# A mixture-of-experts kernel: the second product of a tile woven in quarters into the next tile's first product

### Which function is being tuned?

```python
def _L0_ffn_ref(x, W_gate, W1, b1, W2, b2):
    gate = jnp.einsum('bsd,de->bse', x, W_gate)
    kth = jax.lax.top_k(gate, K)[0][..., -1:]
    mask = jax.nn.softmax(jnp.where(gate >= kth, gate, -jnp.inf), axis=-1)
    h = jax.nn.relu(jnp.einsum('bsd,edh->bseh', x, W1) + b1)
    y = jnp.einsum('bseh,ehd->bsed', h, W2) + b2
    return (y * mask[..., None]).mean(axis=-2)
...
    h = h + _L0_ffn_ref(_layernorm(h, axis=-1), ...)
    return h
```

### Which lines change?

TensorE no longer does a tile's two products one after the other. In one step it does the second product of the tile before and the first product of this tile in quarters, in the fixed order given in `step`; this goes on across the border of two experts. The loop over experts is unrolled. In each expert the raising of the next expert's weights follows the step of the expert's first tile, and TensorE waits for w_low at the same place. The token's number and weights travel in a load of their own (meta), the number as an integer; y is released in halves, the biases of all experts are loaded once, and the weights of a ninth expert are no longer loaded and split. The core of the diff, mostly added lines:

```diff
-        xe = sb("xe", [P, SUB, ROW])
+        xe = sb("xe", [P, SUB, D])
+        meta = sb("meta", [P, 2, SUB, 1 + E])
+        meta_rows = meta[:].rearrange("p k s c -> p (k s) c")
+        ids = sb("ids", [P, SUB], I32)
+        wcol = sb("wcol", [P, SUB])
         xh, xl = sb("xh", [P, DC, TILE], F32R), sb("xl", [P, DC, TILE], F32R)
...
+        zero = sb("zero", [P, D])
+        b2_s = sb("b2_s", [P, E, D])
...
+        def steps_of_expert(eng, e, step):
+            t0, t1 = tiles_of(eng, e)
+            full = full_of(eng, e)
+            with eng.If(full > t0 + 1):
+                with eng.Fori(t0 + 1, full) as t:
+                    step(t, e, SUB, e, SUB)
+            last = e + 1 == E
+            with eng.If(t1 > full):
+                step(full, e, 1, e, SUB)
+                step(t1, None if last else e + 1, SUB, e, 1)
+            with eng.Else():
+                step(t1, None if last else e + 1, SUB, e, SUB)
+            return t0
...
+            load(0, 0, 0)
+            sp.dma_start(b2_s[:], b2.partition_broadcast(P)).then_inc(b2_in, 16)
+            for e in range(E):
+                t0, t1 = tiles_of(sp, e)
+                if e:
+                    load(t0, e, t0)
+                if e + 1 < E:
+                    sp.wait_ge(w_low, 2 * e + 2)
+                    sp.dma_start(w1raw[:], w1_v[e + 1]).then_inc(w_raw, 16)
+                    sp.dma_start(w2raw[:], w2_v[e + 1]).then_inc(w_raw, 16)
+                with sp.If(t1 > t0 + 1):
+                    with sp.Fori(t0 + 1, t1) as t:
+                        load(t, e, t0)
...
+            def scatter(t):
+                slot = (t % 2) * SUB
+                pool.wait_ge(meta_in, 16 * t + 16)
                 for s in range(SUB):
+                    pool.wait_ge(added, 16 * (SUB * t + s + 1))
+                    pool.sem_inc(y_free, 1)
+                    if s == 0:
+                        nc.gpsimd.tensor_copy(ids[:], meta_rows[:, ds(slot, SUB), 0].bitcast(I32)
+                                              ).then_inc(ids_ready, 1)
+                        pool.wait_ge(ids_ready, t + 2)
+                    pool.wait_ge(y_ready, SUB * t + s + 1)
+                    waited(pool, pool_waited)
                     nc.gpsimd.indirect_dma_start(
-                        out=out, out_offset=bass.IndirectOffsetOnAxis(ap=meta_i[:, s:s + 1], axis=0),
+                        out=out, out_offset=bass.IndirectOffsetOnAxis(ap=ids[:, s:s + 1], axis=0),
                         in_=y[:, s, :], in_offset=None, bounds_check=TOKENS + DUMP - 1, oob_is_err=True,
                         compute_op=ALU.add).then_inc(added, 16)
-                    pool.wait_ge(added, 16 * (SUB * t + s + 1))
-                    pool.sem_inc(y_free, 1)
-                scatter_ids(t + 2)
-            each_expert(pool, tile, behind_first=split_next)
+            for e in range(E):
+                t0, t1 = tiles_of(pool, e)
+                if e + 1 < E:
+                    pool.wait_ge(w_high, 2 * e + 4)
+                    split_low(nc.gpsimd, (e + 1) % 2)
+                with pool.Fori(t0, t1) as t:
+                    scatter(t)
+            pool.wait_ge(added, 16 * (SUB * t1 + 1))
+            waited(pool, pool_waited)
...
+            def step(t, e1, n1, e2, n2):
+                if e1 is not None:
+                    relu(t, e1, 0, n1)
+                    relu(t, e1, 1, n1)
+                if e2 is not None:
+                    act.wait_ge(wcol_ready, t + 1)
+                    for s in range(n2):
+                        act.wait_ge(s2_done, SUB * t + s + 1)
+                        nc.scalar.activation(y1[:, s, :], bank_y[s][:, D:2 * D], ACT.Copy,
+                                             scale=wcol[:, s:s + 1]).then_inc(y1_ready, SUB // n2)
+                if e1 is not None:
+                    relu(t, e1, 2, n1)
+                    act.wait_ge(s1_done, 4 * t + 4)
+                    high_x(t + 1)
+                    relu(t, e1, 3, n1)
...
+            high_x(0)
+            step(0, 0, SUB, None, SUB)
+            for e in range(E):
+                if e + 1 < E:
+                    act.wait_ge(w_raw, 32 * e + 64)
+                    nc.scalar.copy(w2hl[(e + 1) % 2][:, :, 0:D], w2raw[:]).then_inc(w_high, 1)
+                steps_of_expert(act, e, step)
...
+            def hidden(t, q, subs):
+                v, n = slice(2 * q, 2 * q + 2), P * subs
+                dve.wait_ge(hid_ready, HC * t + 2 * q + 2)
+                nc.vector.tensor_copy(hh[:, v, 0:n], hid[:, v, 0:n]).then_inc(hh_ready, 1)
+                dve.wait_ge(hh_ready, HC // 2 * t + q + 1)
+                nc.vector.tensor_tensor(hl[:, v, 0:n], hid[:, v, 0:n], hh[:, v, 0:n].bitcast(F32),
+                                        ALU.subtract).then_inc(hl_ready, 1)
+            def step(t, e1, n1, e2, n2):
+                if e1 is not None:
+                    hidden(t, 0, n1)
+                    hidden(t, 1, n1)
+                if e2 is not None:
+                    for s in range(n2):
+                        dve.wait_ge(y1_ready, SUB * t + s + 1)
+                        nc.vector.scalar_tensor_tensor(y2[:, s, :], bank_y[s][:, 0:D], wcol[:, s:s + 1],
+                                                       y1[:, s, :], ALU.mult, ALU.add).then_inc(y2_ready, SUB // n2)
+                if e1 is not None:
+                    hidden(t, 2, n1)
+                if e2 is not None:
+                    for s in range(n2):
+                        dve.wait_ge(y2_ready, SUB * t + s + 1)
+                        dve.wait_ge(y_free, SUB * t + s + 1)
+                        nc.vector.scalar_tensor_tensor(y[:, s, :], b2_s[:, e2, :], wcol[:, s:s + 1],
+                                                       y2[:, s, :], ALU.mult, ALU.add).then_inc(y_ready, SUB // n2)
+                if e1 is not None:
+                    low_x(t + 1)
+                    hidden(t, 3, n1)
+                    if e2 is not None:
+                        dve.wait_ge(y_ready, SUB * t)
+                    slot = (t % 2) * SUB
+                    dve.wait_ge(meta_in, 16 * t + 16)
+                    waited(dve, dve_waited)
+                    nc.vector.tensor_copy(wcol[:], meta_rows[:, ds(slot, SUB), 1 + e1]).then_inc(wcol_ready, 1)
+            dve.sem_inc(wcol_ready, 1)
+            dve.sem_inc(y2_ready, SUB)
+            dve.sem_inc(hl_ready, HC // 2)
+            dve.wait_ge(b2_in, 16)
+            low_x(0)
+            step(0, 0, SUB, None, SUB)
+            for e in range(E):
+                if e + 1 < E:
+                    dve.wait_ge(w_raw, 32 * e + 64)
+                    nc.vector.tensor_copy(w1h[(e + 1) % 2][:], w1raw[:]).then_inc(w_high, 1)
+                steps_of_expert(dve, e, step)
...
+            def second_product(t, e, q, subs):
+                k = e % 2
+                if q == 0:
+                    pe.wait_ge(y2_ready, SUB * t)
+                pe.wait_ge(hl_ready, HC // 2 * t + q + 1)
                 for s in range(subs):
+                    for c in (2 * q, 2 * q + 1):
                         nc.tensor.matmul(bank_y[s][:], hh[:, c, P * s:P * s + P], w2hl[k][:, c, :],
                                          start=(c == 0), stop=False)
                         last = nc.tensor.matmul(bank_y[s][:, 0:D], hl[:, c, P * s:P * s + P], w2hl[k][:, c, 0:D],
                                                 start=False, stop=(c == HC - 1))
+                    if q == 3:
+                        last.then_inc(s2_done, SUB // subs)
+            def step(t, e1, n1, e2, n2):
+                order = ((2, 0), (2, 1), (1, 0), (2, 2), (1, 1), (2, 3), (1, 2), (0, 0), (1, 3))
+                for product, q in order:
+                    if product == 2 and e2 is not None:
+                        second_product(t, e2, q, n2)
+                    if product == 1 and e1 is not None:
+                        first_product(t, e1, q, n1)
+                    if product == 0 and e1 is not None:
+                        transpose(t + 1)
+            pe.sem_inc(s2_done, SUB)
+            pe.wait_ge(w_low, 2)
+            transpose(0)
+            step(0, 0, SUB, None, SUB)
+            for e in range(E):
+                if e + 1 < E:
+                    pe.wait_ge(w_low, 2 * e + 4)
+                steps_of_expert(pe, e, step)
```

More of the change, by code:

```diff
@@ L100, in build @@
         b1_s = sb("b1_s", [P, E * HC])
-        b2_s = sb("b2_s", [P, 2, D])
         (w_raw, w_high, w_low, b1_in, b2_in) = sems(common, "w_raw", "w_high", "w_low", "b1_in", "b2_in")
@@ L110, in build @@
         attention(nc, sb, sems, ps, cst, ident, table, lists, out, out_steps, txt, xp, tok_wt, tok_b, pos,
-                  pack_a, pack_qk, pack_b, alphas, w1_v, w2_v, b1t, b2, consts, w1h, w1l, w2hl, w1raw, w2raw,
-                  b1_s, b2_s, w_raw, w_high, b1_in, b2_in, split_low)
+                  pack_a, pack_qk, pack_b, alphas, w1_v, w2_v, b1t, consts, w1h, w1l, w2hl, w1raw, w2raw,
```

(212 more changed lines are left out.)

5 lines of the change are left out of this document (removed).

### Where does the old version spend its time?

The page is one execution under the profiler, slowest core; times in us unless marked ns, Lnnn a source line. Parts: engine busy times, 40 slices in busy tenths (PEclk is TensorE's granted clock), DMA queues, the critical chain, the costliest instruction groups (busy, mean ns, idle before and its releaser), DMA issues.

```text
span 1029.1 us, 19313 instructions
## 1 busy us (share of the span) xinstructions
PE 873.9 (85%) x5628; PEld 772.2 (75%) x5629; DVE 611.4 (59%) x1383; ACT 382.2 (37%) x895; POOL 450.9 (44%) x442
## 2 busy tenths in 40 slices
PE   5889798989705799889979997996999799899892
PEld 4767566667604798779869997985998689799792
DVE  5677767676332755655575567547555755656652
ACT  2433446363211433424423353442344234244241
POOL 2643655656560533542363345336333623533532
PEclk9989899999656999989989999998999899899896
DMA  9800222323253135224223422342252152143221
GB/s 359 326 21 22 79 105 74 120 78 111 81 152 108 28 49 126 38 41 124 47 36 52 123 41 41 89 81 36 47 127 43 26 137 38 31 128 47 36 47 20
DMA packets 53723, 85.26 MB, mean 83 GB/s; under 512 B 5312, under 2 KB 45248, under 8 KB 52928
## 3 DMA queue, kind: packets, MB, share of 16 engines
q1 hardware_dynamic: 32608, 56.72, 16.7%
q0 software_dynamic: 19584, 26.67, 15.2%
q10 hardware_dynamic: 1504, 1.56, 0.6%
HBM read 49.67 MB, written 35.25 MB: 83 GB/s over the span
## 4 chain that ended last, share of the span: by engine, by line
PE 27%; DMA 22%; issue 9%; DVE 7%; POOLq 1%; POOL 1%; ACT 1%; DVEq 1%; SPq 0%; ACTq 0%
DMA out<-y,meta_i 22%; PE bank L1244 11%; PE bank L1233 10%; PE bank L1246 5%; DVE y L1195 3%; DVE hh L1174 3%; DVE hl L1179 1%; PE bank L1214 1%; POOL meta_w L1074 1%; ACT y L1141 1%; DMA xe<-expert_lists 0%; POOLq L1001 0%; DVEq L1022 0%; POOLq L1101 0%; POOL meta_i L1079 0%
## 5 line engine op out<-in xcount | busy, mean ns | idle before, releaser
L1244 PE MATMUL bank<-w2hl,hh 128*128 128x512 f32 x800 | 306.9, 421 | 54.4 <-DVE hl L1179 52.6
L1096 POOL DMA_INDIRECT out<-y,meta_i x104 | 176.8, 1700 | 193.4 <-DMA out<-y,meta_i 168.5
L1233 PE MATMUL bank<-xh,w1h 128*128 128x256 f32 (+1 forms) x832 | 235.3, 283 | 4.3 <-issue 2.7
L1233 PE MATMUL bank<-xl,w1h 128*128 128x256 f32 (+1 forms) x832 | 235.9, 283 | 0.0
L1233 PE MATMUL bank<-xh,w1l 128*128 128x256 f32 (+1 forms) x832 | 234.9, 282 | 0.0
L1244 PEld LDWEIGHTS bank<-w2hl,hh 128*128 128x128 f32 x800 | 159.3, 199 | 100.2 <-DVE hl L1179 66.1
L1246 PE MATMUL bank<-w2hl,hl 128*128 128x256 f32 x800 | 231.5, 289 | 0.0
L1132 ACT ACTIVATE hid<-bank,b_s 128x256 f32<-128x256 f32 (+1 forms) x416 | 170.1, 463 | 140.5 <-PE bank L1233 135.9
L1233 PEld LDWEIGHTS bank<-xh,w1h 128*128 128x128 f32 x832 | 158.2, 190 | 7.9 <-issue 6.0
L1179 DVE TENSOR_TENSOR hl<-hid,hh 128x512 fp32r<-128x512 f32 (+1 forms) x208 | 156.7, 754 | 7.2
L1246 PEld LDWEIGHTS bank<-w2hl,hl 128*128 128x128 f32 x800 | 159.4, 199 | 0.0
(11 more groups left out here) (152 smaller groups left out, 1114.4 us busy)
## 6 DMA issues: line engine op xcount, KB each, us to landing
xe<-expert_lists SPq DMA_DIRECT2D x53, 265.0 KB, 2.9
w1raw<-in_w SPq DMA_DIRECT2D x9, 1024.0 KB, 5.6
w2raw<-in_w SPq DMA_DIRECT2D x9, 1024.0 KB, 8.8
px<-in_xp SPq DMA_DIRECT2D x4, 1536.0 KB, 10.1
out<-h_all SPq DMA_DIRECT2D x12, 512.0 KB, 2.8
h_all<-in_txt SPq DMA_DIRECT2D x1, 4096.0 KB, 19.8
out<-y,meta_i POOLq DMA_INDIRECT x104, 4.0
h_all<-in_pos SPq DMA_DIRECT2D x1, 1536.0 KB, 18.6
```

The costliest lines, as they stand in the source:

```text
L1096: nc.gpsimd.indirect_dma_start(out=out, out_offset=bass.IndirectOffsetOnAxis(ap=meta_i[:, s:s + 1], axis=0), in_=y[:, s, :], in_offset=Non ...
L1233: last = nc.tensor.matmul(bank_s[c // 2][:, TILE * (c % 2):TILE * (c % 2) + n], w[:, d, P * c:P * c + P], x[:, d, 0:n], start=(d == 0 and ...
L1244: nc.tensor.matmul(bank_y[s][:], hh[:, c, P * s:P * s + P], w2hl[k][:, c, :], start=(c == 0), stop=False)
```

### How fast was the old version?

| | |
|---|---|
| time, median of 3 runs | 1035.93 us (1035.61 to 1036.55) |
| span of the profiled execution | 1029.1 us |
| PE busy | 873.9 us (85%) |
| DVE busy | 611.4 us (59%) |
| ACT busy | 382.2 us (37%) |
| POOL busy | 450.9 us (44%) |
| loads of w1raw | 9 |
| first transpose of the expert stage | 319.26 us from the span's start |
| last matmul of the second product | about 1010.7 us |

### What was expected?

The prediction took TensorE to set the pace in the expert stage. 116 us added for split waits, 54 removed, about 3 less for slow clock and about 2 for the bias load: some 60 us more, 1094 us, range 1074 to 1110.

### What happened to the run time?

New time over old: 1.0781, so slower.

The changed kernel takes 1116.94 us (median of 4 runs, 1112.77 to 1118.83), against 1035.87 us before: 81 us more, a ratio of 1.0781 (95% interval 1.0755 to 1.0808). The profiled span grew from 1029.1 to 1116.6 us, by 87.5 us. (The two spans are of single executions, and that of before was quicker than the median: a span of 1029.1 us against 1035.87 us, where after it is 1116.6 against 1116.94. So spans differ by more than times do.

What follows compares the result with a forecast made beforehand.

Steps and rivals of the forecast that it cites:

- the right direction: Whole kernel: slower by over 0.2%, chance 0.93; some 60 us more.
- the main cause: TensorE, behind each expert's first woven step: waits for the next expert's split, seven times, 116 us added.
- the size of one stretch: TensorE's wait per expert: about 7 us until GpSimd is free, then 4.79 + 4.96 us; about 17, first 14.
- The weaving removes these waits: TensorE before the second product: hl is wanted one step later, so 54.4 us of waits go.
- The prediction's way to a gain: Split over before TensorE reaches its wait: only the 54 us go, 982 us; faster by over 0.2%, chance 0.05.
- the larger bias load ahead of the first tile: Ahead of the expert stage's first tile: the larger bias load adds about 2 us.
- a stretch of slow clock that falls away: TensorE behind a stall: one slow-clock stretch goes with the eighth split, about 3 us less.

### Why was the prediction wrong?

The prediction gave the right direction and the main cause, but 1094 us with an upper bound of 1110 (its terms add up to 61 us, which gives 1097), and the kernel took 1117.

- **The main cause, foreseen.** The changed kernel is slower because TensorE waits for the split of the next expert's weights right behind each expert's first step, though it needs them only at the expert's end. The split can't even start before that step's last work and the previous tile's scatters are done. The trace shows 138.0 us of TensorE idle time in 7 stretches that end with that split. With only this wait moved to the first use of the weights the kernel took 1030.93 us instead of 1116.94; with only this wait added to the kernel before, without the weave, that one took 1169.92 instead of 1035.87.
- **The step that failed: the size of one stretch.** The prediction said that GpSimd "comes free about 7 us behind the step; then 4.79 + 4.96 us of split", about 17 us, or 116 us in all. The stretches measured 14.8 us (the first) and 19.7 to 22.1 us (the six others), 138.0 us in all. In one of 20.47 us the split began after 8.4 us rather than 7, took 9.4, and 2.6 us followed that had no term at all: behind the wait TensorE's program first reads the expert's tile numbers from a table. With that reading put ahead of the wait the kernel took 1102.52 us, 14 us less, and the gap was 0.6 us. That is most of the 22 us by which the term was short. The rest is the scatters: in the six later stretches the split began 7.7 to 10.2 us behind the step, 8.6 on average, where the prediction had 7.
- **A term left out: the rows of the next tile come late.** Idle time before the transposes for xe is 43.5 us after and 34.8 us before, but the first wait of the stage is in both (31.7 and 34.8 us), so four new waits make 11.8 us. In the trace the load of the second tile of an expert is issued right behind 2 MB of weights:

```profile
403.91 0.46 SPq L1052 DMA_DIRECT2D w1raw<-in_w  x1
404.42 0.47 SPq L1053 DMA_DIRECT2D w2raw<-in_w  x1
405.44 0.38 SPq L1034 DMA_DIRECT2D xe<-expert_lists  x1
```

The transposes that wait for it start at 413.55 us, 8.1 us behind its issue, where the median landing takes 2.8. That the weights in front of it delay it is argued from these times; no run changed the order.
- **"The weaving removes these waits", credited to the wrong part.** The 54.4 us of waits in front of the second product, nearly all for hl, did go (0.2 us for hl are left). But they went because TensorE stood still during the split and asked for nothing, just as they went (to 5.0 us) in the kernel before with the early wait added. In the woven kernel with this wait moved to the first use, 46.2 us of the same stall come back: VectorE's copy of hidden values, 0.43 us alone, took 9.29 us while GpSimd split the weights. The weave wants hl one step later, but xl and the weighting of y wait behind it in VectorE's order, and these are wanted in the very next step. With the split moved to VectorE as well (2.29 + 2.28 us in place of some 9.4 us on GpSimd) the stall goes, and the woven kernel takes 965.25 us, 7% below the kernel before. The prediction's way to a gain, 982 us if the split is over in time and "only the 54 us go", thus had a real case behind it, but here it took two further changes. What the split on VectorE would give without the weave was not run.
- **Small terms.** The prediction put 2 us on the larger bias load ahead of the first tile. The stage's first product begins 3.3 us earlier instead (318.67 against 321.96 us): its wait for xl does grow from 1.6 to 4.0 us, but the transposes before it begin 5.7 us sooner. Where the stage begins is scatter in good part: in the three other woven kernels, which differ only behind this point, it began at 308.84 to 317.88 us. The prediction took 3 us off for a stretch of slow clock that falls away. Behind a stand of 20.47 us that ended at 437.37 us TensorE ran at half clock (granted 0.50, 1.2 GHz) for 2.7 us, and in the kernel before, behind a wait of 4.42 us, for 5.9 us (440.80 to 446.73, granted 0.50). But such stretches did not grow fewer: matmuls at that pace fill 46.5 us in 12 stretches of the stage, against 47.9 us in 10 before. As half of that time is lost, the slow clock gives back about 1 us. From the start of the last matmul to the end of the span there are 21.3 us instead of 18.5.

The sum in spans: 138.0 - 54.2 + 11.8 - 3.3 + 2.8 = 95.1 us against 87.5 measured. What is missing is 9.2 us less of TensorE's own work, with 1.6 us of small waits against it: from the first transpose to the end of the last matmul, less its idle time, the stage is 623.7 us instead of 632.9. About 1 us of this is the slow clock and some 2.5 us the 11.71 us in place of 11.76 from tile to tile over some 50 tiles; the rest was not taken apart.

### What carries over to other kernels?

When a loop over experts (or layers) is unrolled and software-pipelined, place each engine's wait for the next round's data in front of the instruction that first uses it, and read registers ahead of the wait: here the misplaced wait cost 86 us of 1117, more than the 54.4 us of waits that the weave was to remove. If a trace shows an engine's waits gone, ask whether the change removed them or whether the engine merely stood elsewhere meanwhile. And before reordering around a stall, see who makes it: VectorE instructions that are many times too long beside a GpSimd instruction (here 9.29 us instead of 0.43) suggest moving that work, which was worth 66 us here on top of the weave and the moved wait.

### What did the runs show of the hardware?

- A VectorE copy (0.43 us alone) that started 0.5 us behind the first of two GpSimd subtractions took 9.29 us, until the end of the second; in the kernel before, a subtraction and a copy on VectorE (0.69 and 0.43 us alone) took 4.94 and 4.73 us, one GpSimd instruction each. So the stretch can be that of two GpSimd instructions in a row. The Trainium skill, "SBUF — State Buffer", section "SBUF: two separate sides", says of VectorE operations with two inputs in SBUF (beside a GpSimd operation that reads SBUF), or in a mode that uses two ports, that whichever engine starts first gets the pair of ports that VectorE and GpSimd share for its whole instruction, and that the other fully blocks. The subtraction of 4.94 us, with both inputs in SBUF, agrees; the copy of 9.29 us goes further, as it spans two instructions.
- The same subtraction of 128x2048 float32 numbers took 2.28 to 2.29 us on VectorE, and on GpSimd, with VectorE idle, 4.49 us in each of the eight splits of the kernel before with the early wait. In six of the seven splits of the changed kernel the rows give 4.96 to 5.00 us, though VectorE was idle there too; from the start of one instruction to that of the next it is 4.43 to 4.47 us. The Trainium skill, "GPSIMD Engine Reference", section "3.1 Elementwise — side-by-side cycle accounting", gives 2293 and 4497 ns for an addition of 2048 float32 numbers; the traces agree.
- Reading three numbers from a table into TensorE's registers, which nothing in the profile counts as busy, lay between the release of a wait and the first matmul with some 2 us: in six stretches the gap was 2.5 to 2.6 us with the reading behind the wait, and 0.6 us with it ahead.
